# Feed-forward stage: turning the rounded activations by DMA transposes in place of TensorE transposes

## The diff under test

The TensorE transposes, their two PSUM tiles and the VectorE copies are left out. SyncE issues one DMA transpose for each rounded block, from `kq3` straight to `kq3T`, all on its one queue; the down matmuls wait for these transfers, and VectorE waits for the transfer of four blocks before when it writes a `kq3` buffer. For every tile but the first, SyncE waits ahead of its first transpose until the down matmuls of the tile before are done. The loads of `d_xp` and the stores of `y` move from SyncE's queue to GpSimd's.

```diff
@@ -1444,19 +1443,32 @@
                     for t in range(NTT):
+                        if t >= 1:
+                            sp.wait_ge(dn_mm.sem, t)
+                        for ot in range(8):
+                            n = t * 8 + ot
+                            sp.wait_ge(kq3_ready.sem, n + 1)
+                            kq3T_in[n % NKQ].up(sp.dma_start_transpose(
+                                out=kq3T[:, ot * 512:(ot + 1) * 512]
+                                .rearrange("p (c t) -> p c t", t=128),
+                                in_=kq3[n % NKQ][:]), 16)
+
+                @block.gpsimd
+                def _(pool):
+                    for t in range(NTT):
                         if t >= 2:
-                            sp.wait_ge(y_ready.sem, t - 1)
-                            y_stored[t % 2].up(sp.dma_start(
+                            pool.wait_ge(y_ready.sem, t - 1)
+                            y_stored[t % 2].up(pool.dma_start(
                                 out=d_y[(t - 2) * 128:(t - 1) * 128, :], in_=yt[t % 2][:]), 16)
...
@@ -1473,32 +1485,21 @@
-                    def turn(t, ot):
-                        n = t * 8 + ot
-                        pe.wait_ge(kq3_ready.sem, n + 1)
-                        if n >= 2:
-                            pe.wait_ge(kq3T_out.sem, n - 1)
-                        for c in range(4):
-                            mm = pe.transpose(t_ps8[n % 2][:, c * 128:(c + 1) * 128],
-                                              kq3[n % NKQ][:, c * 128:(c + 1) * 128], identb[:])
-                        kq3_T.up(mm)
-
                     pe.wait_ge(wgu8_in.sem, 256)
                     for t in range(NTT + 1):
                         for ot in range(8):
                             if t < NTT:
                                 gate_up(t, ot)
-                            if t >= 1 and ot >= 1:
-                                turn(t - 1, ot - 1)
                         if t >= 1:
-                            turn(t - 1, 7)
                             if t == 1:
                                 pe.wait_ge(wd8_in.sem, 16 * 32)
                             else:
                                 pe.wait_ge(dn_out.sem, t - 1)
                             for k in range(32):
                                 if k % 4 == 0:
-                                    pe.wait_ge(kq3T_out.sem, (t - 1) * 8 + k // 4 + 1)
+                                    ot = k // 4
+                                    pe.wait_ge(kq3T_in[ot % NKQ].sem,
+                                               16 * (2 * (t - 1) + ot // NKQ + 1))
...
@@ -1531,18 +1532,10 @@
                         if m >= NKQ:
-                            dve.wait_ge(kq3_T.sem, m - NKQ + 1)
+                            dve.wait_ge(kq3T_in[m % NKQ].sem, 16 * (m // NKQ))
...
-                    def turned(t, ot):
-                        m = t * 8 + ot
-                        dve.wait_ge(kq3_T.sem, m + 1)
-                        if t >= 1 and ot == 0:
-                            dve.wait_ge(dn_mm.sem, t)
-                        kq3T_out.up(dve.tensor_copy(kq3T[:, ot * 512:(ot + 1) * 512],
-                                                    t_ps8[m % 2][:]))
```

More of the change, by code:

```diff
@@ L1421, in build_program @@
             dn_ps = psum("dn_ps", [128, 1024], st=p8)
-            t_ps8 = [psum(f"t_ps8_{i}", [128, 512], BF16, st=p8) for i in range(2)]
             wd8_in = Sig(nc, "wd8_in")
@@ L1432, in build_program @@
             kq3_ready = Sig(nc, "kq3_ready")
-            kq3_T = Sig(nc, "kq3_T")
-            kq3T_out = Sig(nc, "kq3T_out")
+            kq3T_in = [Sig(nc, f"kq3T_in{i}") for i in range(NKQ)]
             dn_mm = Sig(nc, "dn_mm")
@@ L1446, in _ @@
                     for t in range(NTT):
+                        if t >= 1:
[10 more added lines that the diff above has]
+                    for t in range(NTT):
                         if t >= 2:
-                            sp.wait_ge(y_ready.sem, t - 1)
-                            y_stored[t % 2].up(sp.dma_start(
+                            pool.wait_ge(y_ready.sem, t - 1)
+                            y_stored[t % 2].up(pool.dma_start(
                                 out=d_y[(t - 2) * 128:(t - 1) * 128, :], in_=yt[t % 2][:]), 16)
-                            sp.wait_ge(y_stored[t % 2].sem, 16 * (t // 2))
-                        xp8_in[t % 2].up(sp.dma_start(out=yt[t % 2][:],
-                                                      in_=d_xp[t * 128:(t + 1) * 128, :]), 16)
+                            pool.wait_ge(y_stored[t % 2].sem, 16 * (t // 2))
+                        xp8_in[t % 2].up(pool.dma_start(out=yt[t % 2][:],
+                                                        in_=d_xp[t * 128:(t + 1) * 128, :]), 16)
                     for t in range(NTT - 2, NTT):
-                        sp.wait_ge(y_ready.sem, t + 1)
-                        y_stored[t % 2].up(sp.dma_start(
+                        pool.wait_ge(y_ready.sem, t + 1)
+                        y_stored[t % 2].up(pool.dma_start(
                             out=d_y[t * 128:(t + 1) * 128, :], in_=yt[t % 2][:]), 16)
                     for i in range(2):
-                        sp.wait_ge(y_stored[i].sem, 16 * (NTT // 2))
+                        pool.wait_ge(y_stored[i].sem, 16 * (NTT // 2))
                 @block.tensor
@@ L1580, in _ @@
                                                            axis=AX.X, apply_absolute_value=True))
-                            if t >= 1 and ot >= 1:
-                                turned(t - 1, ot - 1)
                         if t < NTT:
@@ L1597, in _ @@
                             dve.wait_ge(dve_done.sem, dve_done.n)
-                        if t >= 1:
-                            turned(t - 1, 7)
                     finish(NTT - 1)
```

## The computation

```python
h = _layernorm(x) * (1 + cb) + sb
x = x + gb * ffn(h)                       # x: (4, 4096, 1024)

def ffn(x):                               # hidden 1024, inner 4096
    gate = silu(bitlinear(x, w_gate))
    up = bitlinear(x, w_up)
    return bitlinear(gate * up, w_down)

def bitlinear(x, w):                      # w: ternary, x: rounded to -128..127 by row
    scale = 127.0 / clip(max(abs(x), axis=-1), 1e-05)
    xq = clip(round(x * scale), -128.0, 127.0) / scale
    return einsum('bsi,oi->bso', xq, weight_quant(w))
```

## The kernel as it stood

| what | value |
|---|---|
| time, median of 3 runs | 3363.08 us (lowest 3361.0) |
| profiled execution: its time / its span | 3352.89 us / 3351.4 us |
| TensorE matmul busy, whole span | 3090.6 us (92%), 23108 instructions |
| VectorE / ScalarE busy | 2372.2 us (71%) / 1673.5 us (50%) |
| stretch 2700 to 3300 us: TensorE / VectorE / ScalarE busy | 600.0 / 292.4 / 144.5 us |
| granted TensorE clock in that stretch | 1.00 |
| DMA share of that stretch | 0.06 to 0.08 |

### One profiled run, no edit

One profiled execution on the slowest core, in us unless ns is written; L12 is line 12 of the kernel. 1 busy time (PEld: TensorE's weight loads), 2 busy tenths in 40 slices (PEclk: granted clock), 3 DMA queues, 4 the chain that ended last, 5 costly groups with the idle time before them and its releaser, 6 DMA issues. The chain is left out here.

```text
span 3351.4 us, 63485 instructions; the slowest of 8 cores (3332.0 to 3351.4 us)
## 1 busy us (share of the span) xinstructions
PE 3090.6 (92%) x23108; PEld 1233.8 (37%) x23108; DVE 2372.2 (71%) x2648; ACT 1673.5 (50%) x1873; POOL 320.7 (10%) x579
## 2 busy tenths in 40 slices
PE   0799988894799999999999999999999799999998
PEld 0344432331233333333333333333344344444444
DVE  5667736793688889888888888889856544445543
ACT  3454317793766666666666666666534322222221
POOL 1233222220210000000000000000000000000000
PEclk9999998996899999999999999999999899999999
DMA  6866428679633114113123131121164200000000
GB/s 215 255 213 216 156 85 267 193 227 117 194 82 105 52 44 115 46 47 106 50 79 80 44 110 52 47 75 61 36 223 132 88 20 20 26 26 26 26 26 26
DMA packets 176476, 335.64 MB, mean 100 GB/s; under 512 B 71168, under 2 KB 101312, under 8 KB 174384
## 3 DMA queue, kind: packets, MB, share of 16 engines
q0 software_dynamic: 58832, 200.79, 19.8%
q1 hardware_dynamic: 115040, 122.41, 13.4%
q10 hardware_dynamic: 2304, 8.39, 0.6%
HBM read 246.58 MB, written 79.71 MB: 97 GB/s over the span
## 5 line engine op out<-in xcount | busy, mean ns | idle before, releaser
L1068 DVE SCALAR_TENSOR_TENSOR plo<-p 128x1024 bf16<-128x1024 f32 x1024 | 1201.1, 1220 | 298.9 <-ACT p L955 295.4
L955 ACT ACTIVATE p<-s_ps,negCp 128x1024 f32<-128x1024 f32 x1024 | 1089.3, 1111 | 526.7 <-PE s_ps L864 526.3
L864 PE MATMUL s_ps<-qg,kg 64*128 64x512 bf16 x6144 | 767.9, 382 | 102.6 <-ACT p L955 90.4
L887 PE MATMUL o_ps<-p,vg 128*64 128x512 bf16 x4096 | 648.0, 396 | 0.0
L864 PEld LDWEIGHTS s_ps<-qg,kg 64*128 64x128 bf16 x6144 | 259.1, 95 | 599.7 <-issue 370.7
L887 PE MATMUL o_ps<-plo,vg 128*64 128x512 bf16 x2048 | 392.2, 380 | 13.8 <-DVE plo L1068 12.6
L370 PE MATMUL ring<-wvp,hp 128*128 128x512 bf16 x1536 | 340.1, 383 | 68.2 <-ACT wvp L438 59.1
L1470 PE MATMUL g_ps<-wg,kq2T 128*128 128x512 fp8e4 x1024 | 389.3, 380 | 1.6 <-PEq L1212 1.6
L1472 PE MATMUL u_ps<-wu,kq2T 128*128 128x512 fp8e4 x1024 | 389.2, 380 | 0.0
L899 PE MATMUL sum_ps<-p,onesb 128*32 128x512 bf16 x2048 | 330.3, 401 | 0.0
L899 PE MATMUL sum_ps<-plo,onesb 128*32 128x512 bf16 x2048 | 314.2, 385 | 0.0
(11 more groups left out here) (176 smaller groups left out, 2368.9 us busy)
## 6 DMA issues: line engine op xcount, KB each, us to landing
xn<-xs SPq DMA_DIRECT2D x32, 512.0 KB, 9.9
xb<-xT SPq DMA_DIRECT2D x8, 2048.0 KB, 20.1
d_h<-hp POOLq DMA_DIRECT2D x16, 1024.0 KB, 5.5
d_v<-vo POOLq DMA_DIRECT2D x64, 256.0 KB, 2.4
abuf<-wgT POOLq DMA_DIRECT2D x32, 512.0 KB, 6.2
dbuf<-wmodT POOLq DMA_DIRECT2D x32, 512.0 KB, 5.8
abuf<-wuT POOLq DMA_DIRECT2D x32, 512.0 KB, 6.0
dbuf<-wgT POOLq DMA_DIRECT2D x32, 512.0 KB, 4.9
```

Of the source, the lines that this page charges most:

```text
L864: mm = pe.matmul(s_ps[it % 2][:, hh * 512:(hh + 1) * 512], kg[lp][t2][base:base + 64, kc * 128:(kc + 1) * 128], qg[rp][t2][base:base + 64, ...
L887: pe.matmul(o_ps[b % 2][64 * hh:64 * hh + 64, :], vg[lp][t2][:, vcol:vcol + 64], rt[:, hh * 512:(hh + 1) * 512], start=(pi == 0 and kc == ...
L955: p_ready.up(act.activation(p32[it % NP][:], s_ps[it % 2][:], AF.Exp, bias=negCp[:, pair:pair + 1], scale=0.125))
L1068: plo_ready.up(dve.scalar_tensor_tensor(plo[it % NP][:], p32[it % NP][:], CENTRE, phi[it % NP], op0=AL.mult, op1=AL.subtract))
```

## On the chip

Faster: a run takes 0.67% less time than it did.

| | before | after |
|---|---|---|
| time, median of 4 runs each | 3362.79 us (lowest 3361.0) | 3339.29 us (3333.43 to 3346.54) |
| ratio of the times | | 0.9933, 95% interval 0.9908 to 0.9958 |
| profiled execution: time / span | 3352.89 / 3351.4 us (core 5) | 3339.47 / 3337.9 us (core 7) |
| first gate matmul of the stage, mean of 8 cores | 2632.9 us (2623.0 to 2642.8) | 2644.3 us (2632.9 to 2655.8) |
| from there to the start of the last down matmul, by core | 702.1 to 702.8 us | 672.4 to 672.9 us |

The kernel is 0.7% faster, 23.5 us by the medians. One execution of the kernel before took 3755.7 us; it moves that median by 0.3 us and is left out of the ratio, as executions in which one die ran at a lower clock are left out of what follows.

The account below looks back on a forecast made before the run. The prediction took TensorE, which never stops in the feed-forward stage, as the bound: 3363 - 26 (fifteen steady tiles) - 5 (last tile) = 3332 us, with the added transposes hidden; range 3320 to 3420 us.

Parts of the forecast that it names:

- each group of four TensorE transposes costs one matmul slot: Feed-forward stage: TensorE never stops, so a group of four transposes costs as much as one matmul, 0.22 us.
- fifteen tiles give back 26 us: Steady feed-forward tiles: removing eight transpose groups, 1.8 us a tile, gives 15 x 1.8 = 26 us on TensorE's path.
- the last tile gives 4 to 7 us: End of the stage: last down matmuls start once the first transpose has landed, not after all eight groups; 4 to 7 us.
- the added DMA transposes hide: Steady tiles: one 128 KB transpose per group on one queue, 2.0 us by estimate, hides behind TensorE's 41.5 us tile.
- VectorE's copies were worth nothing, as said: Feed-forward stage: VectorE loses 128 copies, which it had time for, so no gain was counted.
- 2.0 us each: Estimated time of one DMA transpose: 512 packets of 256 B over 16 engines at 62 ns of an engine on average.
- 5.2 us to spend: Steady tiles: TensorE needs eight transposes in 41.5 us, 5.2 us each.
- The feared case of 7 us apiece: Steady tiles: small pieces make each transpose 7 us, the queue sets the pace, 3550 us; slower by over 2% 0.32.
- stays ahead: Last tile: quantising, going on at 3323.69 with 0.54 us apiece, was to keep ahead of the down matmuls.
- -31 us: Whole kernel: 26 us from the steady tiles and 5 us from the last tile, taken off 3363 us.

## Looking back

### Why the prediction was right, and which of its terms were off

The prediction said that each group of four TensorE transposes costs one matmul slot, that fifteen tiles give back 26 us, that the last tile gives 4 to 7 us, and that the added DMA transposes hide: 3332 us, within 2%. Measured were 3339.3 us, ratio 0.9933 (0.9908 to 0.9958).

**The main cause is TensorE's slots.** TensorE was never idle in the steady part of the feed-forward stage, so every instruction taken from it shortens the stage. There 120 groups of four transposes went, and the time from the first to the last gate matmul fell from 663.3 to 637.0 us, with 118 of the 120 in between. With idle transposes put back into the changed kernel, awaited by nobody and with no copies, it was 663.3 us again, and the stage up to the last down matmul grew from 672.6 to 699.2 us. With the last two groups the predicted 26 us were 26.7 us. Nothing else in the change paid or cost anything in these tiles.

**VectorE's copies were worth nothing, as said.** With 128 copies of 0.416 us put back on VectorE alone the stage up to the last down matmul stayed at 672.6 us.

**The transposes hide, with a wide margin, but not for the price estimated.** The prediction took 2.0 us each from the mean packet time of the queue and had 5.2 us to spend. The packets it counted, 512 of 256 B, fit the count after the change (with 32 small ones). The price has two parts that the packet sum did not tell apart: 2.4 us from issue to landing, which a tile's order of work hides, and 1.28 us of SyncE's issue, which sets how many can follow each other. With each transpose made three times a tile still took 41.44 us, with each made six times 68 us. The feared case of 7 us apiece was far off. The Trainium skill, "VectorE: DVE Perf Modes", section "The three transpose paths", states 1309 ns for a 128x128 tile by DMA; four of those would be 5.2 us, by that page an estimate at the very edge of the 5.2 us to spend. Here a block of four such tiles holds the queue for 1.28 us and lands in 2.4 us, and the measurement decides.

**The last tile gave 3.2 us, not the 4 to 7 us (5 in the sum).** The prediction let the down matmuls start when the first transpose has landed and said that the rounding "stays ahead" of them. The start was right, 2.69 us after the matmuls before in place of 9.3 us. The rounding does not stay ahead: VectorE rounds the second block only after it has finished the second-last tile, at 3309.97, and TensorE waited another 2.93 us for that block's transpose. The larger part of the miss is something that the prediction did not have at all. A 512 KB store, issued by GpSimd 0.04 us after the second transpose, stretched that one from 2.42 to 3.98 us, and TensorE came back at a granted clock of 0.63 to 0.73. With the last two stores issued by SyncE, behind the transposes, the second wait is 1.38 us, the clock stays at 1.00 and the stage is 3.3 us shorter: the last tile then gives 6.5 us, inside the 4 to 7 us, although the rounding is just as late. The kernel before had lost clock here too: its last 64 down matmuls took 15.28 us, those of the changed kernel 15.8 us, against 13.98 us at full clock.

**One term was missing: the end.** The prediction did not price the move of the stores to GpSimd. From the start of the last down matmul to the end of the span there are 9.6 to 9.7 us in place of 6.2 to 6.3 us, 3.4 us more. With the last stores on SyncE it is 6.2 to 6.3 us again. Most of it is not the transfer. In the changed kernel GpSimd issues the last store at 3332.06, 0.57 us after VectorE's last row has ended; it lands 2.9 us later, and the span ends another 2.9 us later, at 3337.9. From SyncE these are 0.07, 2.6 and 0.3 us. What GpSimd does in its last 2.9 us was not tried.

So the sum should have read -26.7 - 3.2 + 3.4 = -26.5 us in place of -31 us. The medians differ by 23.5 us, and the interval of the ratio (0.42% to 0.92% of 3363 us, 14 to 31 us) holds both. The rest lies ahead of the stage, whose first matmul started between 2616 and 2656 us in six profiles of kernels that are equal up to there. Why that part varies was not tried. That the whole time came within some 7 us of the 3332 us is therefore partly luck: the kernel before took 3361 to 3363 us when it was compared with the changed one, and 3341 to 3361 us when it was run again beside the experiments. The stage, which agrees to 0.7 us over the cores, carries the result.

### What to carry to other kernels

Where TensorE runs without a gap, as in these tiles, an instruction moved off it pays the distance between starts (0.22 us for four 128x128 transposes), not its duration in the rows; work moved off VectorE, which had idle time, paid nothing. A DMA transpose took that work over for nothing because other matmuls stood between the rounding and the use. Ask for its pace (1.28 us for 128x512 here) in the steady part, and for its landing (2.4 us, plus what shares the engines) at the last tile, where nothing hides it. When transfers are moved to make room on a queue, price the last ones of them: here the stores on GpSimd took back 3.4 us at the end and 3.3 us by colliding with a transpose, 6.7 us together of the 33.2 us that the rest of the change was worth.

### What the runs showed of the hardware that was not expected

- The issue of one 128x512 bf16 transpose holds SyncE 1.18 us, and transposes follow each other every 1.28 us; meanwhile the 16 DMA engines are about half busy (0.49). In the kernel before, 32 plain 128 KB loads of the down weights held SyncE for 15.75 us, 0.49 us each.
- The changed kernel, whose last act is a store from GpSimd, ended 2.9 us after that store had landed; from SyncE, with the last store issued at 3315.52 and 2.6 us to landing, the span ended at 3318.4, 0.3 us after it.
- At the last tile of the changed kernel a wait of 2.7 us was followed by a granted clock of 1.00, and a second one of 2.9 to 3.0 us, eight matmuls later, by 0.63 on core 7; with a second wait of 1.38 us the clock stayed at 1.00. The length of a wait alone does not tell: on one core of the kernel with the idle transposes the clock after a first wait of 2.69 us was 0.57.
